# Graph attention and routed experts on one core: running the first expert groups inside the last graph slots

**Profile.** One profiled execution on the slowest core, in us unless ns is written; L12 is line 12 of the kernel. 1 busy time (PEld: TensorE's weight loads), 2 busy tenths in 40 slices (PEclk: granted clock), 3 DMA queues, 4 the chain that ended last, 5 costly groups with the idle time before them and its releaser, 6 DMA issues. The chain is left out here.

```text
span 688.5 us, 17144 instructions
## 1 busy us (share of the span) xinstructions
PE 609.9 (89%) x4170; PEld 501.1 (73%) x4171; DVE 511.0 (74%) x2133; ACT 462.0 (67%) x972; POOL 405.7 (59%) x553
## 2 busy tenths in 40 slices
PE   3889999999999999999999750699999999999993
PEld 2667777777777777777777530598889889888993
DVE  4698999999999999999998635355555656555561
ACT  1569999999999999998999750445354444535450
POOL 5133767676767667676766445046556565555566
PEclk9999999999999999999999975799999999999998
DMA  5531212121312121212110002122223232232321
GB/s 142 139 91 49 77 53 88 50 91 50 90 52 90 53 87 54 85 57 82 59 53 30 20 28 79 48 62 75 80 66 83 70 81 72 66 84 64 80 56 31
DMA packets 66327, 47.61 MB, mean 69 GB/s; under 512 B 9144, under 2 KB 60856, under 8 KB 66259
## 3 DMA queue, kind: packets, MB, share of 16 engines
q1 hardware_dynamic: 56626, 29.15, 16.0%
q0 software_dynamic: 8480, 17.13, 7.8%
q10 hardware_dynamic: 1152, 0.54, 0.3%
HBM read 29.13 MB, written 18.17 MB: 69 GB/s over the span
## 5 line engine op out<-in xcount | busy, mean ns | idle before, releaser
L424 POOL DMA_INDIRECT rows<-rowb,desti x128 | 140.4, 1097 | 106.8 <-DVE desti L1095 75.6
L837 ACT ACTIVATE hT<-ps,b1f 128x512 f32<-128x512 f32 x136 | 93.4, 690 | 126.6 <-PE ps L571 125.6
L451 POOL DMA_INDIRECT out<-xb,desti x136 | 132.8, 977 | 49.3 <-issue 49.3
L689 PE MATMUL ps<-wd,hT 128*128 x1088 | 126.9, 275 | 0.0
L569 PE MATMUL ps<-xT_hi,w_hi 128*128 128x512 f32 x264 | 115.7, 438 | 9.7 <-ACT xT_hi L777 3.0
L689 PEld LDWEIGHTS ps<-wd,hT 128*128 128x128 f32 x1088 | 124.2, 192 | 0.1
L570 PE MATMUL ps<-xT_hi,w_lo 128*128 128x512 f32 x264 | 106.6, 404 | 0.0
L571 PE MATMUL ps<-xT_lo,w_hi 128*128 128x512 f32 x264 | 106.5, 403 | 0.0
L786 ACT ACTIVATE hT<-ps,b1f 128x512 f32<-128x512 f32 x128 | 81.3, 693 | 1.9 <-PE ps L571 1.5
L1192 DVE TENSOR_TENSOR xT_lo<-ps,xT_hi 128x512 fp32r<-128x512 f32 x34 | 23.5, 691 | 70.8 <-ACT xT_hi L828 56.3
L569 PEld LDWEIGHTS ps<-xT_hi,w_hi 128*128 128x128 f32 x264 | 50.9, 193 | 28.6 <-issue 11.3
(11 more groups left out here) (149 smaller groups left out, 1342.9 us busy)
## 6 DMA issues: line engine op xcount, KB each, us to landing
rowb<-rows SPq DMA_DIRECT2D x132, 66.0 KB
xb<-x SPq DMA_DIRECT2D x32, 256.0 KB, 2.9
adjb<-adj SPq DMA_DIRECT2D x32, 256.0 KB, 3.3
out<-xb,desti POOLq DMA_INDIRECT x136, 2.3
rows<-rowb,desti POOLq DMA_INDIRECT x128, 2.3
bd<-L_ffn_bd SPq DMA_DIRECT2D x1, 512.0 KB, 6.4
rows<-padrow ACTq DMA_DIRECT2D x4, 66.0 KB, 1.7
rows<-padrow SPq DMA_DIRECT2D x4, 66.0 KB, 2.1
```

The source lines that it names most:

```text
L424: nc.gpsimd.indirect_dma_start(rows[:, :], bass.IndirectOffsetOnAxis(desti[:, g.ring, b:b + 1], 0), rowb[:, g.ring, b, :], None, bounds_ch ...
L451: nc.gpsimd.indirect_dma_start(out_rows[:, :], bass.IndirectOffsetOnAxis(ctok[:, q.ring, b:b + 1], 0), cout[:, q.ring, b, :], None, bounds ...
L689: m = nc.tensor.matmul(bank(B_Y + q.two)[:, b, :], chT[:, q.two, h, b * P:(b + 1) * P], wd[:, bass.ds(w * (NCH * C) + h * C, C)], start=(h ...
L837: nc.scalar.activation(chT[:, q.two, h, :], ps[:, B_CHID + h, :], ACT.Gelu, bias=b1f[:, h:h + 1]).then_inc(C_["hid"], 1)
```

**Old kernel.**

- median of 3 runs (lowest to highest): 688.82 us (688.27 to 690.43)
- the profiled execution: its time, its span: 690.29 us, 688.5 us
- busy: TensorE, VectorE, ScalarE, GpSimd: 609.9, 511.0, 462.0, 405.7 us
- mean granted TensorE clock: 0.966 of full
- DMA: 47.61 MB, 69 GB/s

**Computes.**

```python
f = layernorm(x)
h = f @ W
logits = swap(h @ a_1) + h @ a_2 + (h @ a_12) @ swap(h)
p = softmax(where(adj > 0, leaky_relu(logits, 0.2), -9e15))
x = x + elu(f @ W_1 + (p @ f) @ W_2)              # stage 1: graph attention
f = layernorm(x).reshape(-1, 128)                 # 16384 tokens
H = gelu(f @ W1 + b1)                             # 512 wide
probs = softmax(H @ Wg + bg); e = argmax(probs)   # 8 experts
x = x + probs[e] * (H @ Wd[e] + bd[e])            # stage 2: one expert for each token
```

**Change tried.** Expert group q now has slot 27 + q in one numbering with the graph slots (0 to 38), so groups 0 to 11 run in slots that still hold graph work; `slot` of each engine calls the expert steps behind or between the graph steps. The tiles of groups 0 to 15 are taken from those that the first 18 graph groups fill completely; a first table for these 64 tiles is computed by VectorE at the end of slots 24 to 26 (`first_tiles`). A second table covers the other 72 tiles, computed in slots 38 to 40 (`last_tiles`), and the loads of group 16 wait for it, for the padding rows and for all scatters. The expert stage gets SBUF buffers of its own; its PSUM banks in shared slots are ones that graph steps use too, with waits between both. GpSimd stores the outputs of a shared slot right behind that slot's scatters. All loads of rows now come from the SyncE queue. The hardware loops are gone: every slot is written out.

```diff
-    DEPTH1, PEEL1 = 7, NG
-    DEPTH2, PEEL2 = 4, 8
+    DEPTH1 = 7
+    GA = NG // 2 + 2
+    TA = (GA * N - NE * (P - 1)) // P // TPG * TPG
+    TB = NT - TA
+    QA = TA // TPG
+    T0 = GA + 9
+    END1 = NG + DEPTH1
+    SLOTS = T0 + NQ + 3
...
-        crow = rowb
-        cxn, chT = xn2, hT
-        cx_hi, cx_lo = xT_hi, xT_lo
-        cout = xb
-        ctok = desti
+        crow = sb("crow", [P, RING, TPG, ROW])
+        cxn, chT = sb("cxn", [P, 2, TPG, C]), sb("chT", [P, 2, NCH, N])
+        cx_hi, cx_lo = sb("cx_hi", [P, 2, N], F32R), sb("cx_lo", [P, 2, N], F32R)
+        cout = sb("cout", [P, RING, TPG, C])
+        ctok = sb("ctok", [P, RING, TPG], I32)
...
+        def c_slot(t):
+            return Group(t.n - T0)
+        def shared(t):
+            return t.n < END1
+        def hid_bank(q, h):
+            return (7, 6, 7, 6)[h] if q + 1 + T0 < END1 else B_CHID + h
+        def hid_before(q, h):
+            earlier = [(p, k) for p in range(max(0, q - 1), q + 1) for k in range(NCH) if (p, k) < (q, h)]
+            n = [p * NCH + k + 1 for p, k in earlier if hid_bank(p, k) == hid_bank(q, h)]
+            return n[-1] if n else 0
...
+        def y_bank(q):
+            return B_L if q + 2 + T0 < END1 else B_Y + q % 2
...
+        def first_full(eng):
+            for s in sent:
+                eng.wait_ge(s, 16 * TPG * GA // 2)
+            eng.wait_ge(row_tab_ok, 1)
         def scratch_full(eng):
             for s in sent:
                 eng.wait_ge(s, 16 * TPG * NG // 2)
             eng.wait_ge(pads_sent, 16 * NE)
             eng.wait_ge(pad0_sent, 16)
-            eng.wait_ge(row_tab_ok, 1)
+            eng.wait_ge(row_tab_ok, 2)
...
             def load_rows(t):
-                q = back(t, 0, NQ)
+                q = back(c_slot(t), -1, NQ)
                 if q is None:
                     return
+                if q.n == 0:
+                    first_full(sp)
+                if q.n == QA:
+                    scratch_full(sp)
                 after(sp, C_["out"], q, RING)
-
-                for b in range(TPG // 2 if isinstance(q.n, int) and q.n < 2 else TPG):
-                    r = sp.value_load(row_tab[0:1, bass.ds(q.n * TPG + b, 1)], min_val=0, max_val=NE * REGION)
+                for b in range(TPG):
+                    r = sp.value_load(row_tab[0:1, q.n * TPG + b:q.n * TPG + b + 1], min_val=0, max_val=NE * REGION)
                     sp.dma_start(crow[:, q.ring, b, :], rows[bass.ds(r, P), :]).then_inc(rows_in[q.ring], 16)
-            slots(sp, load_rows, NQ, 0, PEEL2)
+            for n in range(SLOTS):
+                t = Group(n)
+                load_rows(t)
+                load(t)
+                if n == END1 - 1:
+                    pad(sp, range(0, NE // 2))
+                if n == END1:
+                    pad(sp, range(NE // 2, NE))
...
+            def send_out(t, by=None):
+                q = back(c_slot(t), by or (3 if shared(t) else 2), NQ)
+                if q is None:
+                    return
+                plain(pool, of(C_["out"], q))
+                plain(pool, of(C_["ids"], q))
+                plain(pool, landed(out_sent[q.two], q, TPG, 2))
...
             def slot(t):
                 send(t, range(TPG))
+                send_out(t)
...
+                    send_out(t, 2)
...
+                after(pe, C_["out"], c_slot(t), 3)
...
+            def c_xT(t):
+                q = back(c_slot(t), 0, NQ)
+                if q is None:
+                    return
+                after(pe, C_["xn"], q)
+                after(pe, C_["x_lo"], q, 1)
+                if shared(t):
+                    after(pe, S["gsum_ok"], t, 6, last=NG)
+                for b in range(TPG):
+                    m = nc.tensor.transpose(bank(B_TR)[:, b, :], cxn[:, q.two, b, :], ident[:])
+                m.then_inc(C_["xT_ps"], 1)
+            def c_hid(t, chunks):
+                q = back(c_slot(t), 1, NQ)
+                if q is None:
+                    return
+                after(pe, C_["x_hi"], q)
+                after(pe, C_["x_lo"], q)
+                for h in chunks:
+                    if shared(t) and h < 2:
+                        pe.wait_ge(S["hid_ok"], min((t.n - 5) * NCH + (2, 4)[h], NG * NCH))
+                    if hid_before(q.n, h):
+                        pe.wait_ge(C_["hid"], hid_before(q.n, h))
+                    hidden(h, ps[:, hid_bank(q.n, h), :], cx_hi[:, q.two], cx_lo[:, q.two]).then_inc(C_["hid_ps"], 1)
+            def c_experts(t):
+                q = back(c_slot(t), 2, NQ)
+                if q is None:
+                    return
+                if q.n == 0:
+                    pe.wait_ge(wd_tab_ok, 1)
+                    pe.wait_ge(wd_loaded, 16)
+                if q.n == QA:
+                    pe.wait_ge(wd_tab_ok, 2)
+                return nc.values_load_multi_w_load_instructions(
+                    wd_tab[0:1, q.n * TPG:(q.n + 1) * TPG], [mybir.EngineType.PE], min_val=0, max_val=NE - 1,
+                    skip_runtime_bounds_check_because="counted upwards from 0 and clamped to NE - 1")[1]
+            def c_y(t, experts):
+                q = back(c_slot(t), 2, NQ)
+                if q is None:
+                    return
+                after(pe, C_["hid"], q, 0, NCH)
+                if y_before(q.n):
+                    pe.wait_ge(C_["out"], y_before(q.n))
+                if shared(t):
+                    after(pe, S["leaky_ok"], t, 2, last=NG)
+                for b in range(TPG):
+                    for h in range(NCH):
+                        m = nc.tensor.matmul(bank(y_bank(q.n))[:, b, :], chT[:, q.two, h, b * P:(b + 1) * P],
+                                             wd[:, bass.ds(experts[b] * (NCH * C) + h * C, C)], start=(h == 0),
+                                             stop=(h == NCH - 1))
+                    m.then_inc(C_["y_ps"], 1)
...
+                experts = c_experts(t)
                 t_hout(t)
                 t_rank(t)
-
...
+                c_hid(t, (0, 1))
+                c_xT(t)
+                c_hid(t, (2, 3))
+                c_y(t, experts)
...
+                c_gelu(t, (0, 1))
+                c_hi(t)
+                c_gelu(t, (2, 3))
             def slot_c(t):
-                c_gelu(t)
+                c_gelu(t, range(NCH))
                 c_hi(t)
-            slots(act, slot_c, NQ, DEPTH2, PEEL2)
+            for n in range(END1):
+                slot(Group(n))
+            for n in range(END1, SLOTS):
+                slot_c(Group(n))
...
+            def first_tiles(t):
+                if t.n == GA + 6:
+                    step(V.memset(taken[:], 0.0))
+                    dve.wait_ge(S["carried"], GA)
...
+                if t.n == GA + 7:
+                    step(V.tensor_scalar(gain[:], full[:], -float(P), float(REGION), ALU.mult, ALU.add))
+                    passed(TA)
+                    starts_of(TA, gain)
+                    V.tensor_scalar(row_tab[:, 0:TA], trow[:, 0:TA], float(NE * REGION), None,
+                                    ALU.min).then_inc(row_tab_ok, 1)
+                    experts_of(TA, 0)
+                if t.n == GA + 8:
+                    step(V.tensor_tensor(left[:], full[:], incl[:], ALU.subtract))
+                    step(V.tensor_scalar(room[:], left[:], float(TA), None, ALU.add))
+                    step(V.scalar_tensor_tensor(taken[:, 0:NE], room[:], 0.0, full[:], ALU.max, ALU.min))
+            def last_tiles(t):
+                if t.n == END1 - 1:
+                    dve.wait_ge(S["carried"], NG)
+                    V.tensor_copy(next_row[:], carry[:]).then_inc(pads_ready, 1)
+                    step(V.tensor_tensor(cnt[:], carry[0:1], region0[0:1], ALU.subtract))
...
+                    step(V.tensor_tensor(left[:], ntile[:], taken[:, 0:NE], ALU.subtract))
+                    ends(left)
...
+            def c_out(t, by):
+                q = back(c_slot(t), by, NQ)
+                if q is None:
+                    return
+                plain(dve, landed(out_sent[q.two], q, TPG, RING))
+                plain(dve, of(C_["turn"], q, RING))
+                V.tensor_copy(ctok[:, q.ring], crow[:, q.ring, :, TOKEN].bitcast(I32)).then_inc(C_["ids"], 1)
+                after(dve, C_["y_ps"], q, 0, TPG)
+                after(dve, C_["biased"], q)
+                for b in range(TPG):
+                    m = V.scalar_tensor_tensor(cout[:, q.ring, b, :], bank(y_bank(q.n))[:, b, :],
+                                               crow[:, q.ring, b, PROB:PROB + 1], crow[:, q.ring, b, 0:C],
+                                               ALU.mult, ALU.add)
+                m.then_inc(C_["out"], 1)
...
+                c_lo(t, 1)
+                c_out(t, 3)
...
+                c_norm(t)
+                c_bias(t, c_experts(t))
+                first_tiles(t)
+                last_tiles(t)
...
+                last_tiles(t)
+            for n in range(END1):
+                slot(Group(n))
```

(185 more changed lines are left out.)

145 lines of the change are left out of this document (52 added, 93 removed).

**After the run.** Faster: a run takes 0.77% less time than it did.

| | before | after |
|---|---|---|
| median | 688.67 us (4 runs) | 683.52 us (4 runs, 682.90 to 684.98) |
| ratio, 95% interval | | 0.9923 [0.990, 0.9947] |
| profiled execution: time, span | 690.29, 688.5 us | 684.98, 683.2 us |
| mean granted TensorE clock | 0.966 | 0.975 |

The account below looks back on a forecast made before the run. VectorE and GpSimd's loop was to bound shared slots, TensorE later groups. From slot 27 at about 295.5: 4.5 (first table), 45, 114 and 36 put group 12 at 495; plus 174 gave 669 us, range 655 to 688.

Parts of the forecast that it names:

- the tail: All that follows the normalisation of group 12, taken to last 173.8 us as in the kernel before.
- The first table: VectorE's early table in slots 24 to 26, claimed to add 4.5 us to them.
- The loop of scatters, stores and power on GpSimd: Shared slots: claimed to close each at 11.8 + 5.5 + 2, 19.3 us, above TensorE's 11.8 + 7.
- Slots 30 to 35: Six shared slots, put at 114 us in the sum.
- The feared chain of over 22 us a slot: Shared slots: in-order queues chain up, TensorE's last product to next slot, giving about 696 us; slower had chance 0.09.
- Slots 27 to 29: The first three shared slots, put at 45 us in the sum.
- Slots 36 to 38: The last three shared slots, with little graph work, put at 36 us in the sum.
- Hides the second table behind groups 12 to 15: Expert stage after the shared slots: second table and read-back claimed hidden behind these groups, with no time added.
- Groups at 7.04 us to the end: Expert stage: a group costs 7.04 us from the third on, set by TensorE, kept within the unchanged 173.8 us.
- 26 us from the last normalisation to the end: End of the program, not priced separately: part of the 173.8 us behind group 12, taken as unchanged.
- The sum: Whole kernel: group 12 normalised at 495 us, then 174 us as before, giving 669 us.

**Why the prediction was wrong, though the shared slots took what it said.**

**The main cause of the 5.2 us.** Writing out the expert stage, without its hardware loop, brings by itself nearly as much as the whole change. With only that done to the kernel before, it took 0.9934 of the old time [0.991, 0.9958], against 0.9923 [0.990, 0.9947] for the whole change. In the loop one group in four took 7.54 us instead of 6.9, with TensorE idle for 0.51 us waiting on nothing; written out, a group took 6.86 us instead of 7.04, 5.1 us over 28 groups. The Trainium skill, "Runtime: NRT & Kernel Launch", section "Instruction fetch mechanics", names a taken branch whose target lies outside what was prefetched as a stall. The trace fits that in that the idleness came five times between 500 and 650 us in the loop and not once written out; no run separated fetching from the rest of a branch.

The rest of the change nearly cancels. With the code written out, the early first table and the expert stage's own buffers, but no shared slot, the kernel took 0.9867 of the old time [0.9843, 0.9892], 4.6 us less than with writing out alone. Sharing slots 27 to 38 then brought it back to 0.9923, 3.9 us more. No run separates the early table from the buffers and from the queue of the loads.

**The step that failed.** The prediction put the gain into the shared slots: group 12, the first behind them, would be normalised 20 us sooner (495 instead of 514.7), and everything behind it would take as long as before, 173.8 us. Group 12 came at 500.5, and then 182.7 us followed. Most of that excess is GpSimd's DRAIN, the instruction that ends its program: it took 14.3 us instead of 7.2, and in the last 8 us nothing else ran. Taking the tail as a constant is the step that failed most, 7.5 us. That sharing brings the long DRAIN is shown; what GpSimd does in it stays open. It was long (14.2 to 14.3 us) in every kernel that began sharing at slot 27, but for the one with an extra DRAIN, and short (7.2 to 7.5) in all that began at 32, 36 or 39. A pause of 14.8 us on GpSimd did not shorten it, and the kernel that starts at slot 36 has a short one with a pause of only 2.9 us; an extra DRAIN in the middle of the expert stage took half of the excess.

**Point by point**, as profiled:

- The first table, forecast at 4.5 us over slots 24 to 26: it took 4.7 (slot 27 began at 300.26 instead of 295.54).
- The loop of scatters, stores and power on GpSimd as what closes a shared slot, at about 19 us a slot: right. Slots 30 to 35 took 19.4 each, 116.5 instead of the 114 in the sum. With the stores moved behind the powers they took 18.3, and the kernel 0.9869 of the old time. There VectorE waits longer for TensorE's product, 23.3 us between 340 and 460 us instead of 8.2. The feared chain of over 22 us a slot did not come.
- Slots 27 to 29, forecast 45 us: 43.4. Slots 36 to 38, forecast 36 us: 40.3. So group 12 came at 500.5 instead of 495, a miss of 5.5.
- "Hides the second table behind groups 12 to 15": this step failed. The table stands in VectorE's order between one group's output and the next one's normalisation, and TensorE waits for that. These three steps took 25.7 us instead of 21.1 (24.0 in the trace with the pause, whose code is the same up to there). With the four long steps of the table done twice the kernel took 3.3 us more, for 2.6 us of work.
- Groups at 7.04 us to the end: 6.87 from group 15 on, 3.1 us less in 18 groups. That the loop's removal has a value of its own was missed.
- 26 us from the last normalisation to the end: 33.5. This is the largest miss; 7.1 of its 7.5 us are the longer closing DRAIN.
- The sum: 5.5 + 4.5 - 3.1 + 7.5 = 14.4 us, from 668.8 forecast to 683.2 measured. Both are spans; the sum was given as the time, which is 1.8 us longer (684.98 against 683.2). That the measured time still fell inside the stated range is owed in part to luck: the loop's removal, which the sum leaves out, gave 3.1 us back. The forecast of a 20 us gain did not hold.

**Was the earliest start the best?** The prediction priced slots and groups as if it were. The same kernel with other starts says no. Sharing slots 36 to 38 alone gave 0.9767 of the old time, 16 us; in its trace the DRAIN is 7.1 us shorter than in the changed kernel and the last normalisation comes at 645.1 instead of 649.7. Sharing slots 32 to 38 gave 0.9825 and a last normalisation at 650.2, no sooner than without sharing (650.6). But full graph slots are not without room: with the twelve slots shared and only the stores moved out of the loop over GpSimd, the last normalisation came at 642.3, the earliest of all. What made that kernel end no sooner than the one without sharing (0.9869 and 0.9867) is the DRAIN of 14.2 us. A kernel with both the early groups and the short DRAIN was not run.

**What to carry to other kernels.**

More overlap is not better by itself: here sharing no slot took 0.9867 of the old time, the last three 0.9767, the last seven 0.9825, all twelve 0.9923. Ask for each shared slot which in-order queue closes it, and move work out of that queue; moving four stores to another place in GpSimd's order was worth 1.1 us a slot. When a change does several things, price the plain one (here, writing out the loop) by itself, since it may be worth as much as the whole. Read the trace behind the last useful instruction, for an engine's closing DRAIN can hold the end of the program. Small table work on an engine that is not the limiting one is free only if no later step in that engine's order feeds the limiting one within the same slot.

**What the runs showed of the hardware that was not expected.**

- Moving expert groups into graph slots from slot 27 on doubled the DRAIN that ends GpSimd's program, from 7.2 to 14.3 us. It ended 2.1 us behind its last indirect store in the kernel before and 9.2 us behind it in the changed one, with the same 264 indirect transfers in both, and all output data landed by 675.2 us in the latter. What sets this is open.
- A hardware loop of four groups on all engines cost about 0.9 us in 28 (28.3 against 27.4 us for four groups of the same kernel written out), 0.5 us of it as plain idleness of TensorE at its first matmul.
- TensorE's granted clock was 0.51 of full between 420 and 440 us before, where the engine was busy for 6.3 of the 20 us; with the hole filled (17.3 us busy) it was 0.91 there.
